# A score product moved ahead of a value product, and the second half of an input loaded as two transfers

## The diff under test

VectorE does the last score product of the second half before the value product of chunk 7 of the first half. The second half of the first x (input chunks 2 and 3) is loaded by two transfers, each with a semaphore's count of its own; VectorE makes the low part of chunk 2 before it waits for chunk 3, and TensorE does all three passes of chunk 2, for keys and queries, before those of chunk 3.

```diff
+        last_x_in = sem("last_x_in")
...
             load(("q", 0))
-            load_x(0, 1)
+            sp.dma_start(x_raw[:, 0, KC - 2, :], xT[0, 1][:, 0, :]).then_inc(x_in[0][1], 16)
+            sp.dma_start(x_raw[:, 0, KC - 1, :], xT[0, 1][:, 1, :]).then_inc(last_x_in, 16)
             load(("k", 1))
...
-            first, second = range(KC // 2), range(KC // 2, KC)
+            first = range(KC // 2)
             keys_of(0, 0, first)
             warm_up(WARM_BETWEEN)
             queries_of(0, 0, first)
             last = (0, 1, KC - 1)
-            for passes in (PASSES[0::2], PASSES[1:2]):
-                keys_of(0, 0, second, passes=passes, last=last)
-                queries_of(0, 0, second, passes=passes, last=last)
+            for k in range(KC // 2, KC):
+                for passes in (PASSES[0::2], PASSES[1:2]):
+                    keys_of(0, 0, range(k, k + 1), passes=passes, last=last)
+                    queries_of(0, 0, range(k, k + 1), passes=passes, last=last)
...
-            dve.wait_ge(x_in[0][1], 16)
+            x_low(2)
+            dve.wait_ge(last_x_in, 16)
             dve.tensor_copy(x_hi[:, 0, KC - 1, :], x_raw[:, 0, KC - 1, 0:XCOLS]).then_inc(last_x_hi_ready, 1)
-            x_low(2)
             x_low(3)
...
+            score_terms(1, 7)
             value_terms(0, 7)
-            score_terms(1, 7)
             logits_shifted(1)
```

## The computation

```python
q = (x @ WQ_w + WQ_b).reshape(4, 1024, 16, 64)
k = (x @ WK_w + WK_b).reshape(4, 1024, 16, 64)
ak = (ax @ WK_w + WK_b)            # one key and one value of the condition
av = (ax @ WV_w + WV_b)
K = concatenate([ak, k[l-1], k[l], k[l+1]])    # per token l, zeros outside
V = concatenate([av, k[l-1], k[l], k[l+1]])
alphas = softmax(einsum('blhd,blhjd->blhj', q, K) / 8)
att = einsum('blhj,blhjd->blhd', alphas, V)
return x + att @ WO_w + WO_b       # x is (4, 1024, 512), float32
```

## Where the time went without the edit

| what | value |
|---|---|
| time, median of 3 runs | 88.12 us (87.91 to 88.25) |
| profiled execution: its own time | 88.19 us |
| its span, first to last instruction, slowest core | 86.4 us |
| spans of the 8 cores | 84.9 to 86.4 us |
| TensorE busy | 80.2 us, 93% of the span |
| VectorE busy | 66.1 us, 77% |
| GpSimd busy | 58.8 us, 68% |
| ScalarE busy | 38.1 us, 44% |
| transfers of x_raw, 264 KB each, issue to landing | 6.1 us (median of 4) |

### One profiled run, no edit

One profiled execution on the slowest core, in us unless ns is written; L12 is line 12 of the kernel. 1 busy time (PEld: TensorE's weight loads), 2 busy tenths in 40 slices (PEclk: granted clock), 3 DMA queues, 4 the chain that ended last, 5 costly groups with the idle time before them and its releaser, 6 DMA issues.

```text
span 86.4 us, 1573 instructions; the slowest of 8 cores (84.9 to 86.4 us)
## 1 busy us (share of the span) xinstructions
PE 80.2 (93%) x578; PEld 71.8 (83%) x578; DVE 66.1 (77%) x97; ACT 38.1 (44%) x93; POOL 58.8 (68%) x64
## 2 busy tenths in 40 slices
PE   5996879999999999999999999996999999999950
PEld 4784769999999997999999996992788888888840
DVE  2064424785578886995999899999797999999990
ACT  6324297846869180699153464242320042332200
POOL 0000089999999999719999999999760389994000
PEclk9999999999999999999999999999999999999999
DMA  2989997899899984469994100000004993000076
GB/s 15 306 120 276 298 323 204 227 289 231 225 311 358 269 252 137 121 171 209 305 248 104 67 0 0 0 0 8 4 0 27 191 207 62 0 0 0 0 275 211
DMA packets 7447, 13.07 MB, mean 151 GB/s; under 512 B 912, under 2 KB 1296, under 8 KB 7440
## 3 DMA queue, kind: packets, MB, share of 16 engines
q1 hardware_dynamic: 6912, 11.93, 48.8%
q0 software_dynamic: 528, 1.05, 7.4%
HBM read 11.93 MB, written 1.05 MB: 150 GB/s over the span
## 4 chain that ended last, share of the span: by engine, by line
PE 58%; DVE 20%; DMA 9%; issue 3%; ACT 2%; SPq 2%; POOL 1%; DVEq 0%
PE ps_k L342 24%; PE ps_q L342 24%; DMA raw<-in_wk 9%; DVE value_terms_apart L651 5%; DVE wk_lo L663 5%; PE ps_o L403 3%; DVE x_raw L651 3%; DVE raw L698 2%; DVE value L658 2%; PE ps_o L438 2%; POOL wk_lo L776 1%; PE ps_o L442 1%; PE ps_o L439 1%; DVE x_raw L632 1%; SPq L303 1%
## 5 line engine op out<-in xcount | busy, mean ns | idle before, releaser
L776 POOL TENSOR_TENSOR wk_lo<-raw,wk_hi 128x512 fp32r<-128x512 f32 x7 | 9.2, 1321 | 10.7 <-ACT wk_hi L507 10.7
L651 DVE SCALAR_TENSOR_TENSOR value_terms_apart<-keys,key_to_value,ps_s 128x768 f32<-128x768 f32 x12 | 12.0, 1003 | 0.6 <-PE ps_s L416 0.6
L808 POOL TENSOR_TENSOR pair_value<-value_terms_apart 128x256 f32<-128x256 f32 x11 | 9.0, 822 | 4.5 <-DVE value_terms_apart L651 4.5
L342 PE MATMUL ps_q<-x_hi,wq_hi 128*128 128x256 f32 x64 | 10.8, 287 | 0.7 <-ACT wq_hi L507 0.7
L632 DVE SCALAR_TENSOR_TENSOR score_terms_apart<-ps_q,biases,keys 128x768 f32<-128x768 f32 x8 | 8.1, 1014 | 4.2 <-PE ps_q L342 3.0
L342 PE MATMUL ps_k<-x_hi,wk_hi 128*128 128x258 f32 (+1 forms) x64 | 10.7, 287 | 0.6 <-ACT wk_hi L507 0.6
L531 ACT ACTIVATE keys<-ps_k,neg_cond_key 128x257 f32<-128x257 f32 (+1 forms) x16 | 7.6, 475 | 7.9 <-PE ps_k L342 7.9
L342 PE MATMUL ps_k<-x_hi,wk_lo 128*128 128x258 f32 (+1 forms) x64 | 10.6, 285 | 0.1
L342 PE MATMUL ps_q<-x_hi,wq_lo 128*128 128x256 f32 x64 | 10.5, 284 | 0.0
L342 PE MATMUL ps_k<-x_lo,wk_hi 128*128 128x258 f32 (+1 forms) x64 | 10.5, 283 | 0.0
L342 PE MATMUL ps_q<-x_lo,wq_hi 128*128 128x256 f32 x64 | 10.4, 281 | 0.0
(11 more groups left out here) (104 smaller groups left out, 168.7 us busy)
## 6 DMA issues: line engine op xcount, KB each, us to landing
raw<-in_wk SPq DMA_DIRECT2D x8, 256.0 KB, 5.8
raw<-in_wq SPq DMA_DIRECT2D x8, 256.0 KB, 6.0
raw<-in_wv SPq DMA_DIRECT2D x8, 256.0 KB, 5.6
raw<-in_wo SPq DMA_DIRECT2D x8, 256.0 KB, 4.1
x_raw<-in_xT SPq DMA_DIRECT2D x4, 264.0 KB, 6.1
raw<-in_x SPq DMA_DIRECT2D x4, 256.0 KB, 3.7
raw<-in_bo POOLq DMA_DIRECT2D x1, 1024.0 KB, 10.1
out<-raw SPq DMA_DIRECT2D x3, 256.0 KB, 2.2
```

What stands on the lines that cost most here:

```text
L342: mm = pe.matmul(dst, stat[a](k), mov[b](k), start=(a, b, k) == (0, 0, 0), stop=(a, b, k) == last)
L651: dve.scalar_tensor_tensor(value_term[n % V_SLOTS], window(c, h), key_to_value[:, c:c + 1], alpha, ALU.add, ALU.mult).then_inc(value_term_ ...
L776: pool.tensor_tensor(w_lo[w][:, c, :], raw_slot(item), w_hi[w][:, c, :].bitcast(F32), ALU.subtract).then_inc(w_low_pool, 1)
L808: pool.tensor_tensor(pair_value[:, n % PAIRS, :], own[:, 0, :], own[:, 1, :], ALU.add).then_inc(pair_ready, 1)
```

## Timing with the edit

The edit saved 1.3% of the run time.

The changed kernel takes 86.88 us (median of 6 runs, 86.35 to 88.13), beside 88.03 us for the kernel before, measured with it. The ratio is 0.9873, with a 95% interval of 0.9835 to 0.9911: 1.1 us faster. Ratios leave out slow executions, such as the slowest of these six: those over 1.5% above the fastest of the same kernel, or with a lower granted clock on one half of the chip. In a second set of runs, beside its own parts, the whole change took 87.00 us (86.88 to 87.35) and had the ratio 0.9879 (0.9850 to 0.9908).

The account below looks back on a forecast made before the run. It took the mid-kernel VectorE-TensorE handover, then VectorE to the end, as the bound, with the second key weight gating the start. 88.12 - 0.85 (swap) + 0.05 (extra issue) gave about 87.3 us, range 86.95 to 87.85.

Parts of the forecast that it names:

- the term of 0.85 us: Mid-kernel, swapped VectorE products: the spreading of the weights comes about 0.85 us earlier, nearly all reaching the end.
- the charge for the extra issue: At the start: the split's extra issue puts the second key weight's issue some 0.47 us later, charged at 0.05 us.
- what bounds the stretch: Mid-kernel VectorE-TensorE handover: idle times of 0.72 and 0.65 us; the swap starts the last collection 0.93 us earlier.
- the softmax start 0.60 us earlier: VectorE after the swap: softmax waits for the moved value product, ending near 60.4, and starts near 60.45, not 61.05.
- nothing behind the spreading has a time of its own: From the spreading to the end VectorE is the chain, so nearly all of the 0.85 us reaches the end.
- what holds the start back: At the start TensorE's gate is the second key weight; the late x's first-half products lie ahead and win nothing.

## Looking back

### Why the prediction missed by a little, and what holds of it

**What was measured and what causes it.** 86.88 us beside 88.03 before, ratio 0.9873 (0.9835 to 0.9911), 1.1 us faster. The prediction was 87.3 us with a range of 86.95 to 87.85: the direction was right and the gain, 0.8 us, too small, so the time fell 0.07 us under the range. The main cause is the order of two VectorE instructions. With the last score product put ahead of the value product, and nothing else changed, the kernel had the ratio 0.9901 (0.9871 to 0.9931), and on every core the time from the first of these two (the pair) to the first value product of the second half fell from 7.70 to 6.78 us. With the late x (the second half of the first x) in two transfers and its products in the new order, but the two VectorE instructions in the old one, that time stayed at 7.70 us and the ratio was 0.9971 (0.9944 to 0.9998).

**Where the 0.44 us went.** The sum was 88.12 - 0.85 + 0.05 = 87.32, and 86.88 was measured. Of the difference, 0.09 us is the kernel before, which took 88.03 beside the change and not 88.12; 0.07 is the term of 0.85 us, which measured 0.92; 0.05 is the charge for the extra issue, which no run shows; 0.23 stays open. A miss by so little is also chance: in a second set the same kernel took 87.00 us (86.88 to 87.35), inside the range.

**Right: what bounds the stretch.** The prediction said that TensorE idles (0.72 us) until it can collect (sum up) the last score product, that VectorE idles in turn (0.65 us) until that is collected, and that the score product can start one value product, 0.93 us, earlier. The last collection came 1.99 us after the start of the pair and now comes 1.08 us after it, and both idle times are gone. TensorE had little more than this to give: it now starts the last collection 0.32 us after the one ahead of it, without a wait, where it was 1.23 us.

**The step that failed: 0.85 us for the spreading of the weights, which came 0.92 us sooner.** The prediction had the softmax start 0.60 us earlier, at the recorded end of the value product that now stands right ahead of it. It starts before that end: at 58.57, where the record of the value product runs from 57.65 to 58.65. That is 1.85 us after the start of the pair, 2.59 before, so 0.74 us earlier. The last step of the softmax then ended at 62.24, and the spreading began at 62.48, right behind the output product that TensorE started at 62.25. So TensorE's own queue sets the spreading, 4.68 us after the last collection now and 4.70 before, and it had moved with the collection. The prediction had this term, 65.15 less 0.93 being 64.22, named the later of TensorE and the softmax as what sets the start, and still wrote 0.85. The Trainium skill says in "TensorE: Matmul & The Clock Gate", "Step-by-step: what each phase is for", that weight loads may be pulled ahead while the matmuls stay in program order; by that rule the spreading keeps its place behind the output products, and the trace agrees, with 0.23 us from the start of the last of them to its own. The Trainium skill also says, in "VectorE: DVE Perf Modes", "The DRAIN you can't avoid", that a VectorE instruction that is not held starts before the flush behind the one ahead of it is over; the 0.92 us between starts of instructions that last 1.00 us agree.

**Right: nothing behind the spreading has a time of its own.** From the first value product of the second half to the end, cores took 20.24 to 20.53 us before and 20.23 to 20.50 after.

**Wrong for part of the cores: what holds the start back.** The prediction read one core, on which TensorE waits for the second key weight, and concluded that the products of the late x lie ahead of that wait and win nothing. In the kernel before this weight is on the chain that ended last on two cores of eight, the second query weight on two, the first query weight on one, and the late x itself on three. So the late x could win something on some cores. By the times, what it wins is small or nothing: with the two transfers alone, the ratio was 0.9989 (0.9971 to 1.0006). On one core of that run the first chunk of the late x was in its high part at 7.39, and ScalarE then still waited 1.69 us for the second key weight. The charge of 0.05 us for the later issue of that weight is neither shown nor excluded. The issue came 0.48 us later and this did not show in its landing: its high part began at 8.52 to 9.48 over the eight cores after the change, at 8.49 to 10.45 before. The Trainium skill gives, in "DMA: Bandwidth & Descriptors", "Specifications", 512 B as the least size for full rate; the halves of x have rows of 1,056 B, 264 elements of 4 B, and no run shows a loss from them.

**Open: the last 0.2 us.** The whole change ran 0.21 us faster on its median core than the swap of the two instructions alone on the same chip. But the two transfers with the swap (ratio 0.9893) and the new order of products with the swap (0.9896) were no different from the swap alone (0.9901) within their intervals, and without the swap the transfers and the order moved the median core by 0.03 us. The slowest core's span was some 0.2 us shorter with the transfers and the order (86.21 against 86.40 us). One mechanism fits but isn't shown: in one profile of each kernel, the late x was on the chain of 7 of 24 cores when it came in one transfer, of 3 of 16 with two transfers and the old order of products, and of 1 of 24 with two transfers and the new order. The times don't confirm it: the median core reached the pair at 57.42, 57.83 and 57.95 us in the three kernels with one transfer, at 57.33 to 57.64 in the five profiles with two, and these overlap. Whether both pieces together shorten the start or it merely scatters, these runs don't tell; the range gave that scatter too little room on the fast side.

### What to carry to other kernels

Where two engines hand work to each other, look at each idle time for the instruction that released it, and at what its engine did just before: an instruction that nobody waits for yet, put ahead of it, costs up to its whole start-to-start time on both engines, as far as the far side has idle time to give back (here 0.91 us between starts). Price the swap from starts (0.93 us), not from recorded durations (1.00 us) or ends, and see whether the far side's queue moves as a whole. A transfer cut in two can help only on cores where its data, and not a weight behind it, ends the wait; read that from the chain of every core, not of the slowest one alone.

### What the runs showed of the hardware that was not expected

The landing of the same early loads differs much from core to core and from profile to profile. With the same single transfer of the late x, the low-part products of the second key weight began at 10.84 to 12.49 us in the kernel before and at 11.43 to 12.71 with the swap alone, though the two kernels are the same up to there. From there to the swapped pair most cores need 45.9 to 46.1 us, so such a delay goes through to the pair and on to the end.

A late first x went with a lower clock on two cores. On core 4 of the profiled execution after the change, ScalarE could start on x only at 6.11 us, 4.26 to 5.47 on the others. From the view of stretches of core 4 (start and end, length, busy time and instructions of TensorE, its weight loads, VectorE, ScalarE, GpSimd, then granted clock, DMA share, GB/s):

```profile
4.00:6.00 2.00, 1.58 (x4) 0.78 (x3) 0.00 (x0) 0.00 (x0) 0.00 (x0) 1.00 0.78 181
6.00:7.00 1.00, 0.33 (x2) 0.30 (x2) 0.44 (x2) 0.73 (x2) 0.00 (x0) 1.00 0.95 215
7.00:8.00 1.00, 0.79 (x5) 0.43 (x4) 1.00 (x3) 0.94 (x2) 0.00 (x0) 1.00 0.86 248
8.00:9.00 1.00, 1.00 (x5) 0.85 (x6) 1.00 (x3) 0.30 (x1) 0.00 (x0) 0.86 1.23 186
9.00:10.00 1.00, 1.00 (x7) 1.00 (x6) 0.97 (x3) 0.33 (x1) 0.59 (x1) 0.50 0.81 168
10.00:11.00 1.00, 1.00 (x7) 1.00 (x7) 0.71 (x1) 0.21 (x1) 0.68 (x1) 0.50 0.86 197
11.00:12.00 1.00, 1.00 (x6) 1.00 (x6) 0.00 (x0) 0.42 (x1) 0.50 (x1) 0.50 1.02 365
```

TensorE was idle for 1.10 us up to 6.67 us and for 0.21 us up to 7.98, and from 9 to 12 us its granted clock was 0.50, the lower level, 1.2 GHz; products of the first half that start 0.12 us apart elsewhere then started 0.21 us apart. The same clock stood from 8 to 10 us on core 3 of the run with the swap alone, whose x was taken up at 5.35 us. It isn't the rule, though: x was taken up at 5.47 us on core 5 of the same execution and on core 3 of the second run of the whole change, and the mean clock of both was 1.000. That the late x caused the lower clock is not shown.
